# Reordering one slot of a windowed attention pipeline: transposes, dense products, scores, values, with scores four groups ahead

**Trace summary.** The page is one execution under the profiler, slowest core; times in us unless marked ns, Lnnn a source line. Parts: engine busy times, 40 slices in busy tenths (PEclk is TensorE's granted clock), DMA queues, the critical chain, the costliest instruction groups (busy, mean ns, idle before and its releaser), DMA issues.

```text
span 1663.7 us, 49474 instructions
## 1 busy us (share of the span) xinstructions
PE 1512.5 (91%) x19768; PEld 1063.3 (64%) x19768; DVE 1310.6 (79%) x2409; ACT 1080.2 (65%) x1750; POOL 1025.1 (62%) x838
## 2 busy tenths in 40 slices
PE   0799999989999999998979999999999999999896
PEld 0376767665657777765556767677556777777555
DVE  4599999865579999996457999998547888888644
ACT  0477777753657787873456777776256787787424
POOL 1278888870058888883016888888103898888500
PEclk9999999999999999999989999999899999999999
DMA  9122222235442222333551233222435111111165
GB/s 229 27 67 69 58 63 58 59 84 111 112 130 65 59 58 62 89 77 71 108 172 40 60 75 89 63 61 68 90 92 171 41 40 39 39 39 29 44 136 177
DMA packets 94574, 134.03 MB, mean 81 GB/s; under 512 B 18200, under 2 KB 67576, under 8 KB 93560
## 3 DMA queue, kind: packets, MB, share of 16 engines
q1 hardware_dynamic: 82536, 100.11, 23.7%
q10 hardware_dynamic: 11920, 32.36, 8.6%
HBM read 78.02 MB, written 27.70 MB: 64 GB/s over the span
## 4 chain that ended last, share of the span: by engine, by line
PE 53%; DVE 13%; POOL 11%; issue 10%; SPq 4%; DMA 4%; ACT 3%; POOLq 0%; ACTq 0%; DVEq 0%
PE ps_t L936 7%; PE ps_s L923 6%; PE ps_t L965 5%; PE ps_o L949 5%; POOL area L337 5%; PE ps_qk L906 5%; DVE area L701 4%; PE ps_s L1028 4%; PE ps_vy L958 4%; PE ps_vy L959 4%; PE ps_vy L912 3%; PE ps_qk L902 3%; DVE sm L710 3%; POOL area L351 2%; PE ps_o L1028 2%
## 5 line engine op out<-in xcount | busy, mean ns | idle before, releaser
L337 POOL TENSOR_TENSOR area<-area,mx 128x768 f32<-128x768 f32 x256 | 376.7, 1472 | 248.4 <-DVE mx L706 248.2
L342 POOL TENSOR_TENSOR area<-area,rc 128x768 f32<-128x768 f32 x256 | 376.4, 1471 | 52.1 <-DVE rc L714 52.0
L436 ACT ACTIVATE area<-area 128x768 f32<-128x768 f32 x256 | 215.8, 843 | 188.8 <-POOL area L337 187.7
L701 DVE TENSOR_TENSOR area<-ps_s,bias 128x768 f32<-128x768 f32 x256 | 244.9, 956 | 93.4 <-PE ps_s L923 87.5
L706 DVE TENSOR_REDUCE mx<-area 128x12 f32<-128x768 f32 x256 | 244.0, 953 | 8.9
L710 DVE TENSOR_REDUCE sm<-area 128x12 f32<-128x768 f32 x256 | 242.5, 947 | 3.9
L440 ACT ACTIVATE area<-ps_t 128x768 f32<-128x768 f32 x256 | 203.3, 794 | 45.8 <-PE ps_t L936 45.7
L936 PE MATMUL ps_t<-idn,area 128*128 128x128 f32 x1536 | 222.8, 281 | 0.8
L949 PEld LDWEIGHTS ps_o<-area,v 128*32 128x32 f32 x6144 | 124.7, 110 | 131.8 <-ACT area L440 97.6
L958 PEld LDWEIGHTS ps_vy<-wp,area 96*128 96x128 f32 x1024 | 160.8, 191 | 72.5 <-issue 58.3
L958 PE MATMUL ps_vy<-wp,area 96*128 96x96 f32 x1024 | 198.1, 275 | 5.5 <-ACT area L447 3.1
(11 more groups left out here) (135 smaller groups left out, 2144.5 us busy)
## 6 DMA issues: line engine op xcount, KB each, us to landing
x<-x ACTq DMA_DIRECT2D x64, 408.0 KB, 7.4
out<-x SPq DMA_DIRECT2D x60, 384.0 KB, 4.9
area<-toep SPq DMA_DIRECT2D x176, 128.0 KB, 3.4
slab<-in_x SPq DMA_DIRECT2D x32, 576.0 KB, 4.6
chunk<-in_x SPq DMA_DIRECT2D x96, 192.0 KB, 4.7
slab<-in_x SPq DMA_DIRECT2D x32, 192.0 KB, 4.9
x<-in_x SPq DMA_DIRECT2D x4, 768.0 KB, 18.1
x<-in_x ACTq DMA_DIRECT2D x4, 768.0 KB, 19.0
```

The lines of the kernel that those rows point to most:

```text
L337: nc.gpsimd.tensor_tensor(s[i % 4], s[i % 4], mx[i % 4][:].unsqueeze(2).broadcast_to([P, GH, N]), ALU.subtract).then_inc(s_sub, 1)
L342: nc.gpsimd.tensor_tensor(s[i % 4], s[i % 4], rc[i % 4][:].unsqueeze(2).broadcast_to([P, GH, N]), ALU.mult).then_inc(s_p, 1)
L436: nc.scalar.activation(s[i % 4], s[i % 4], ACT.Exp).then_inc(s_exp, 1)
L701: tt(s[i % 4].rearrange("p (e j a) k -> p e j (a k)", e=2, a=2), ps_s[:, :, 0:2 * P].rearrange("p j (e n) -> p e j n", e=2), term, ALU.add ...
```

**Starting point.**

| what | value |
| --- | --- |
| time, median of 3 runs | 1667.78 us (1663.07 to 1667.91) |
| profiled execution: time, span | 1665.52 us, 1663.7 us |
| TensorE (PE) busy | 1512.5 us, 91% |
| VectorE (DVE) busy | 1310.6 us, 79% |
| ScalarE (ACT) busy | 1080.2 us, 65% |
| GpSimd (POOL) busy | 1025.1 us, 62% |
| mean granted TensorE clock | 0.98 |

**Task.**

```python
xw = windows(roll(group_norm(x)))                      # (B*256, 64, 96)
q, k, v = heads(xw @ qkv_w.T + qkv_b)
attn = einsum('bhqd,bhkd->bhqk', q * SCALE, k) + bias + MASK
attn = softmax(attn, axis=-1)
out = einsum('bhqk,bhkd->bhqd', attn, v)
x = x + unwindow(out @ proj_w.T + proj_b)
x = x + dynamic_depthwise_conv(group_norm(x))          # second stage, untouched
```

**Change tried.** Scores run four groups ahead instead of three. In TensorE's slot the dense products now come directly after the transposes, and the scores after them, before `attend`. VectorE's iteration begins with the row sum and its reciprocal, then does the copies of values or the addition of the output, and adds the bias and takes maxima last. ScalarE copies the transposes before it takes the exponential, which comes third for `h` = 0 (before `normalise`) and ahead of `evac_q` for `h` = 1. GpSimd's loop is the same but for constants; the prologues of GpSimd and VectorE interleave their steps.

```diff
-AHEAD = 3
+AHEAD = 4
...
# GpSimd
-                        if left >= AHEAD:
-                            sub_max(i + AHEAD, n + AHEAD)
-                        if left >= AHEAD - 1:
-                            mult(i + AHEAD - 1, n + AHEAD - 1)
+                        if left >= 3:
+                            sub_max(i + 3, n + 3)
+                        if left >= 2:
+                            mult(i + 2, n + 2)
...
-                for i in range(AHEAD):
+                for i in range(3):
                     sub_max(i, WG * b + i)
-                for i in range(AHEAD - 1):
-                    mult(i, WG * b + i)
+                    if i > 0:
+                        mult(i - 1, WG * b + i - 1)
...
# ScalarE
-                        if not (last and i + AHEAD - 1 >= 2 * KU):
-                            exp(i + AHEAD - 1, n + AHEAD - 1)
                         evac_pt(n)
+                        more = not (last and i + 3 >= 2 * KU)
                         if h == 0:
                             if not (last and k >= 2):
                                 evac_k(ua + 2, k % 2)
+                            if more:
+                                exp(i + 3, n + 3)
                             if not (last and k >= 1):
...
                                     copy_rows(r - 1, q)
+                            if more:
+                                exp(i + 3, n + 3)
                             if not (last and k >= 1):
                                 evac_q(ua + 3, (k + 1) % 2)
...
# VectorE
-                        if left >= AHEAD:
-                            ahead = i + AHEAD
-                            edge = ahead % (2 * KU) == 2 * KU - 1
-                            bottom = isinstance(r, int) and r + ahead // (2 * KU) == ROWS - 1
-                            add_bias(ahead, n + AHEAD, edge, int(bottom))
-                            row_max(ahead, n + AHEAD)
-                        if h == 1 and not (last and k == KU - 1):
-                            evac_v(ua + 1, (k + 1) % 2, 0)
-                        if left >= AHEAD - 1:
-                            row_sum(i + AHEAD - 1, n + AHEAD - 1)
-                            invert(i + AHEAD - 1, n + AHEAD - 1)
-                        if h == 1 and not (last and k == KU - 1):
-                            evac_v(ua + 1, (k + 1) % 2, 1)
+                        if left >= 2:
+                            row_sum(i + 2, n + 2)
+                            invert(i + 2, n + 2)
                         if h == 0:
                             if stats:
                                 row_chunk(b, r, k)
...
                                 evac_y(b, r if k > 0 else r - 1, (k - 1) % KU)
+                        elif not (last and k == KU - 1):
+                            for w in range(2):
+                                evac_v(ua + 1, (k + 1) % 2, w)
+                        if left >= AHEAD:
+                            ahead = i + AHEAD
+                            edge = ahead % (2 * KU) == 2 * KU - 1
+                            bottom = isinstance(r, int) and r + ahead // (2 * KU) == ROWS - 1
+                            add_bias(ahead, n + AHEAD, edge, int(bottom))
+                            row_max(ahead, n + AHEAD)
...
                 for i in range(AHEAD):
                     add_bias(i, WG * b + i, False, 0)
                     row_max(i, WG * b + i)
-                for i in range(AHEAD - 1):
-                    row_sum(i, WG * b + i)
-                    invert(i, WG * b + i)
+                    if i > 0 and i < AHEAD - 1:
+                        row_sum(i - 1, WG * b + i - 1)
+                        invert(i - 1, WG * b + i - 1)
...
# TensorE
                         transpose(i, n, DENSE if (first and k < 2) or (last and k >= 2) else 0)
-                        if not (last and i + AHEAD >= 2 * KU):
-                            pe.wait_ge(s_add, n + AHEAD)
-                            u = (h + AHEAD) // 2
-                            scores((h + AHEAD) % 2, n + AHEAD, ua + u, (k + u) % 2)
                         if h == 0:
                             if not (last and k >= 2):
                                 keys(ua + 2, k % 2, (k + 2) % KU)
...
                                 val(ua + 1, (k + 1) % KU)
                             if not (last and k >= 1):
                                 queries(ua + 3, (k + 1) % 2, (k + 3) % KU)
+                        if not (last and i + AHEAD >= 2 * KU):
+                            pe.wait_ge(s_add, n + AHEAD)
+                            u = (h + AHEAD) // 2
+                            scores((h + AHEAD) % 2, n + AHEAD, ua + u, (k + u) % 2)
                         attend(h, n, ua, k % 2)
```

**Estimate beforehand.** It took TensorE and VectorE, nearly full in attention, as the bound: their waits for each other, about 31 and 33 us over 128 units, were the most to regain. Two thirds of 31 us, 20 us, gave 1648 us, range 1627 to 1670.

**After the run.** The edit cost 6.4% of the run time.

The changed kernel takes 1777.02 us (median of 4 runs, 1770.1 to 1777.86), the kernel before 1667.85 us on the same chip: the ratio is 1.0642, 95% interval 1.0611 to 1.0672. It is slower by 109 us, where 1648 us was forecast.

The account below looks back on a forecast made before the run.

Parts of the forecast that it names:

- the sum: Attention stage: waits of 0.24 us a unit on TensorE, 0.26 on VectorE; over 128 units about 31 and 33 us.
- can only win back what TensorE and VectorE lose by waiting for each other: Attention stage: both engines nearly full, their work unchanged; at most about 31 us on TensorE, 33 us on VectorE.
- with four groups ahead nothing on the way from scores to transposes gets tight: Attention's path from scores to transposes: running four groups ahead adds no tight place; no size given.
- The gain that was forecast: Attention stage: two thirds of 31 us come back, 20 us, and nothing at the stage's ends.
- its window: Stretch of 135 us in attention, 130 to 265 us, with 15 units of 9.0 us each.
- The two waits that it counted: TensorE in attention: 1.6 us for copied transposes, 2.0 us for the output addition, 0.24 us a unit.
- The rival that was named: ScalarE: queries' eviction behind a waiting exponential delays keys 0.25 us in 128 units; 32 us slower, 1700 us; slower 0.17.

**Why the prediction was wrong.**

The prediction was 1648 us, a gain of 20 us; measured were 1777.02 us, a loss of 109 us.

**The main cause.** On each row of windows a transfer came too late that the sum did not contain. While one sample is in attention, VectorE takes statistics of the next sample's input, one chunk for each unit. SyncE issues in program order the first chunk of a row, then two slab loads that wait for a normalisation by ScalarE, then the second chunk. The change put the exponential ahead of that normalisation, and VectorE's statistics ahead of its bias addition. In the row that was read the second chunk was then issued 3.78 us after the row's first statistics instead of 1.46 us, and after the issues of two row copies of 408 KB had begun, instead of ahead of both. It landed 10.13 us after its issue instead of 5.0 us and held VectorE for 5.08 us. Over the kernel these waits were 99.1 us, against 4.6 us before the change. With the second chunk issued ahead of the slabs, and nothing else altered, the changed kernel took 1639.48 us.

**The step that failed.** The prediction held that the change can only win back what TensorE and VectorE lose by waiting for each other, and that with four groups ahead nothing on the way from scores to transposes gets tight. The second part fits as far as it goes: in the fourth sample, which loads no chunks, the changed kernel ran 31 units in 268.4 us (8.66 us each), against 278.6 us (8.99) before. The first part failed: only this way was looked at, and a wait of VectorE for a load was put at nothing without a reason; it was 99.1 us. ScalarE's program also has a step that releases SyncE's loads, and moving that step moved the load issued behind it. The trace before showed 4.6 us of waits for chunks; that a load is hardly waited for doesn't say how much later it may come.

**Why 99 us of waiting cost 138 us.** Between the changed kernel (span 1775.0 us) and the one with the chunk issued first (1636.8 us) lie 138.2 us: TensorE stood 66.6 us more, and the same 19768 matmuls were busy 71.6 us longer. After a stand in which TensorE was busy 2.14 us of six, its granted clock was 0.50 over the next six, the 1.2 GHz level, and 61 matmuls ran there where 93 ran in the six us ahead of the stand, at the 2.4 GHz level. The mean clock was 0.935; with the chunk in time it was 0.979. The Trainium skill, "TensorE: Matmul & The Clock Gate", Part 1, says that the array's default state is the throttled one and that activity releases it; the trace agrees, with 0.50 behind the stand and 0.97 in the six us that followed, after TensorE had been busy throughout.

**Late issue or shared engines.** Both had a part. With the row copies one unit later, but the normalisation as late as the change made it, chunks landed in at most 6.7 us, the statistics waited 4.0 us and the time was 1637.27 us. With the normalisation put back ahead of the exponential, and the copies left where they were, the second chunk was issued 2.69 us after the row's first statistics and ahead of the copies, the wait was 29.3 us and the time 1662.76 us. So the exponential's place makes 1.1 of the 2.3 us by which the issue came later; that the rest is VectorE's order is not shown. The copies are issued by ScalarE and the chunks by SyncE, and yet the chunk that was read landed in 10.13 us behind the copies in the changed kernel and in 5.0 us ahead of them in the kernel before; the DMA engines were 0.97 busy in the six us behind the late chunk's issue. The Trainium skill, "DMA: Bandwidth & Descriptors", section "Issuing engines are not separate DMA queues", states that DMAs of different issuing engines run on the same 16 DMA engines and interleave; the trace agrees, with these landing times.

**The gain that was forecast.** It is there once the chunk is in time: the kernel is then faster than the kernel before by a ratio of 0.9833 (0.9808 to 0.9857), about 28 us. As the kernel before with the same edit took 1663.43 us, 24 us of it are the new order's, where 20 were forecast. That the sizes are close is in part luck. The sum went by the idle time of TensorE's matmuls (it put 2.0 us in its window down to the output addition, of which the row gives 1.8, a difference of 1.7 us in the sum). The two waits that it counted did go: over the kernel the values' idle time fell from 22.0 to 7.6 us and the value product's from 14.9 us to nothing. But the scores' rose from 19.3 to 35.2 us, the keys' from 1.7 to 12.3 and the queries' from 4.2 to 9.4, so TensorE's idle time as a whole stayed (151.2 and 152.7 us). What fell is its busy time, by 28.4 us (1512.5 to 1484.1) for the same matmuls; the value product has the largest part. First before the change, then in the changed kernel with the chunk issued first:

```profile
L912 PE MATMUL ps_vy<-wqkv,xn 96*128 96x128 f32 x1024 | 148.7, 289 | 14.9 <-DVE x L737 9.5
```

```profile
L914 PE MATMUL ps_vy<-wqkv,xn 96*128 96x128 f32 x1024 | 136.5, 276 | 0.0
```

Which waits had lain inside this busy time is not shown. The weight loads give a hint: those of the values had stood 97.6 us for the copied transposes, where the matmuls of the same line showed 21.9. Before the change:

```profile
L949 PEld LDWEIGHTS ps_o<-area,v 128*32 128x32 f32 x6144 | 124.7, 110 | 131.8 <-ACT area L440 97.6
```

In the changed kernel with the chunk issued first:

```profile
L951 PEld LDWEIGHTS ps_o<-area,v 128*32 128x32 f32 x6144 | 124.7, 109 | 51.3 <-issue 45.2
```

ScalarE is gone from what ended most of this idle time, but the idle time ahead of the scores' weight loads rose meanwhile from 64.9 to 147.2 us.

**The rival that was named.** The keys' wait for a queries' eviction behind an exponential was priced at 0.25 us in each of 128 units, 32 us. It exists, and is 10.4 us in the changed kernel, in 30 waits. It is not what made the kernel slower: with the chunk in time this wait is the same 10.4 us.

**What to carry to other kernels.**

When instructions of an engine change places, follow each of them to everything it releases, DMA issues too: SyncE here issued its loads in program order, so one wait that ended later delayed the load behind it and put it behind other traffic. A load that nobody waits for now can still have little room left (here 2.5 us before the change: it was there 6.5 us after the row's first statistics and wanted after 9.0); compare its issue, its landing time and the moment of its use before moving the step that releases it. Issue a load that is wanted soon ahead of one that must wait for something, and do not take TensorE's idle time for all that its waits cost: here the idle time stayed and the gain came out of the busy time.

**What the hardware showed that was not expected.**

VectorE's stand of some 5 us once in four units cost TensorE about as much in longer busy time, at a mean clock of 0.935 against 0.979, as in standing (71.6 us longer busy beside 66.6 us more idle). And a chunk of 192 KB took 10.13 us to land when 768 KB of slabs and 816 KB of copies inside SBUF were issued within a microsecond ahead of it, against 5.0 us before the change, with the same slabs ahead of it and the copies behind, and at most 6.7 us with the copies moved away.
